# The first chunk made in four quarters, w1's upper half loaded in pieces on ScalarE's queue from the start, its low parts made by GpSimd

## The diff under test

The first chunk's x1 is made in four quarters of 128 columns, each of three items of 6, 6 and 5 tiles. Quarter 0 is made ahead of the units, the other three between them. The second half of w1, before one transfer on the core's main queue behind the loads of the first half chunk, becomes four transfers on ScalarE's queue at the very start. ScalarE makes all of w1's high parts ahead of its first x1 quarter. The four upper low parts, before made by VectorE within the chunk, are made by GpSimd between the gathers of chunk 0 and those of chunk 1. The second transpose of x0 moves behind unit 8.

```diff
-HALF = NC // 2
 HALF_GATHERS = GATHERS // 2
-HALF_ITEMS = 5
-EXTRA = 2 * HALF_ITEMS - ITEMS
-HALF_RING = [(k + 2) % ZRING for k in range(2 * HALF_ITEMS)]
-
-
-FIRST_HALF_AFTER = {5: 5, 9: 6, 13: 7, 17: 8, 22: 9}
-FIRST_ITEM_AFTER = {41: 0, 43: 1, 45: 2, 47: 3, 49: 4, 52: 5, 54: 6, 57: 7, 59: 8}
-FIRST_W1_AFTER = {0: (5,), 1: (6, 7)}
-FIRST_MAKE_HALF_AFTER = {0: 7, 1: 8, 2: 9}
-FIRST_MAKE_ITEM_AFTER = {9: (0, 1), 10: (2, 3), 11: (4, 5), 12: (6,), 13: (7, 8), 15: (9, 10, 11)}
-HALF_X1_AFTER = 6
-
-
-def half_tiles(k):
-
-    r = k % HALF_ITEMS
-    return [T0 - 1] if r == 0 else list(range(2 * QT * (r - 1), 2 * QT * r))
+PARTS = ((0, 6), (6, 12), (12, T0))
+PART_TILES = NC * QT // P
+QUARTER_ITEMS = NQ * len(PARTS)
+EXTRA = QUARTER_ITEMS - ITEMS
+QUARTER_RING = [k % ZRING for k in range(QUARTER_ITEMS)]
+
+
+FIRST_QUARTER_AFTER = {5: 3, 9: 4, 11: 5, 17: 6, 20: 7, 23: 8, 27: 9, 30: 10, 33: 11}
+FIRST_ITEM_AFTER = {42: 0, 45: 1, 46: 2, 49: 3, 50: 4, 53: 5, 54: 6, 57: 7, 59: 8}
+FIRST_X0T_AFTER = 8
+FIRST_COPY_X0T_AFTER = 2
+FIRST_MAKE_QUARTER_AFTER = {0: (3,), 1: (4, 5), 2: (6,), 3: (7,), 4: (8,), 5: (9,), 6: (10,), 7: (11,)}
+FIRST_MAKE_ITEM_AFTER = {9: (0,), 10: (1, 2), 11: (3, 4), 12: (5, 6), 13: (7, 8), 15: (9, 10, 11)}
+QUARTER_X1_AFTER = {2: 1, 5: 2, 8: 3}
+
+
+def part_tiles(k):
+
+    return list(range(*PARTS[k % len(PARTS)]))
 
...
-            def load_w1(half):
-                h = FIELDS // 2
-                sp.dma_start(w1_raw[:, half * h:(half + 1) * h, :], w1[:, half * h:(half + 1) * h, :])\
-                    .then_inc(w1_loaded[half], 16)
-
-            load_w1(0)
+            h = FIELDS // 2
+            sp.dma_start(w1_raw[:, 0:h, :], w1[:, 0:h, :]).then_inc(w1_loaded, 16)
...
-            def load_half(m):
-
-                cols = slice(m * HALF, (m + 1) * HALF)
-                for s2 in range(2):
-                    sp.dma_start(xi[s2 * FIELDS:(s2 + 1) * FIELDS, 0, cols], x0_first[m][0:FIELDS, :])\
-                        .then_inc(xi_loaded[0] if m else xi_first_loaded, 16)
-                for k in range(m * HALF_ITEMS, (m + 1) * HALF_ITEMS):
-                    tiles = half_tiles(k)
+            def load_quarter(q):
+
+                if q < NQ - 1:
+                    sp.dma_start(xi[:, 0, q * P:(q + 1) * P], x0_first[q]).then_inc(xi_first_loaded[q], 16)
...
+                for k in range(q * len(PARTS), (q + 1) * len(PARTS)):
+                    tiles = part_tiles(k)
                     if k >= ZRING:
                         sp.wait_ge(z_ready, k - ZRING + 1)
                     for s2 in range(2):
-                        first = x0_first[m][T0 * s2 + tiles[0]:T0 * s2 + tiles[0] + FIELDS, :]
-                        src = bass.AP(first.tensor, first.offset, [[HALF, FIELDS], [1, len(tiles) * HALF]])
-                        sp.dma_start(xs_half[s2 * FIELDS:(s2 + 1) * FIELDS, HALF_RING[k], 0:len(tiles), :]
-                                     .rearrange("p t n -> p (t n)"), src).then_inc(xs_loaded[HALF_RING[k]], 16)
+                        first = x0_first[q][T0 * s2 + tiles[0]:T0 * s2 + tiles[0] + FIELDS, :]
+                        src = bass.AP(first.tensor, first.offset, [[P, FIELDS], [1, len(tiles) * P]])
+                        sp.dma_start(xs_part[s2 * FIELDS:(s2 + 1) * FIELDS, QUARTER_RING[k], 0:len(tiles), :]
+                                     .rearrange("p t n -> p (t n)"), src).then_inc(xs_loaded[QUARTER_RING[k]], 16)
 
             sp.wait_ge(gathered_first, 16 * HALF_GATHERS)
-            store_half(0, 0, x0_first)
+            store_quarter(0, 0, x0_first[0])
+            store_quarter(0, 1, x0_first[1])
             sp.wait_ge(x0_stored[0], 32)
-            load_half(0)
-            load_w1(1)
+            load_quarter(0)
+            load_quarter(1)
             sp.dma_start(b1_sb[:], b1_row.to_broadcast([P, H])).then_inc(b1_loaded, 16)
             sp.wait_ge(gathered[0], slot_gathers(0, 1))
-            store_half(0, 1, x0_first)
+            store_quarter(0, 2, x0_first[2])
+            store_quarter(0, 3, x0_first[3])
             sp.wait_ge(x0_stored[0], 64)
-            load_half(1)
+            load_quarter(2)
...
+            def make_w1l_high(p):
+                fs = slice(p * FIELDS // W1P, (p + 1) * FIELDS // W1P)
+                pool.wait_ge(w1h_ready, p + 1)
+                nc.gpsimd.tensor_tensor(w1l[:, fs, :], w1_raw[:, fs, :], w1h[:, fs, :].bitcast(F32), ALU.subtract)\
+                    .then_inc(w1l_high_ready, 1)
+
             gather(0, 1, 0, first=True)
+            for p in range(W1P // 2, W1P):
+                make_w1l_high(p)
             gather(1, 2, 1)
             pool.wait_ge(b1_loaded, 16)
             gather(2, 3, 2, fold_after={7: 0}, fold=lambda q: fold(0, 0, q))
...
             act.dma_start(const_sb[:], consts).then_inc(const_loaded, 16)
             act.dma_start(params_sb[:], params).then_inc(params_loaded, 16)
+            for p in range(W1P // 2, W1P):
+                fs = slice(p * FIELDS // W1P, (p + 1) * FIELDS // W1P)
+                act.dma_start(w1_raw[:, fs, :], w1[:, fs, :]).then_inc(w1_high_loaded[p - W1P // 2], 16)
...
                 fs = slice(p * FIELDS // W1P, (p + 1) * FIELDS // W1P)
-                act.wait_ge(w1_loaded[2 * p // W1P], 16)
+                act.wait_ge(w1_loaded if p < W1P // 2 else w1_high_loaded[p - W1P // 2], 16)
                 nc.scalar.activation(w1h[:, fs, :], w1_raw[:, fs, :], ACT.Copy).then_inc(w1h_ready, 1)
...
-            def make_half_x1(m, ready):
-
-                cols = slice(m * HALF, (m + 1) * HALF)
-                act.wait_ge(z_used, (m + 1) * HALF_ITEMS)
-                nc.scalar.activation(x1h[:, 0, cols], half_ps[m], ACT.Identity, bias=bias[:, 0:1])\
-                    .then_inc(ready, 1)
+            def make_quarter_x1(q):
+
+                act.wait_ge(z_used, (q + 1) * len(PARTS))
+                nc.scalar.activation(x1h[:, 0, q * P:(q + 1) * P], quarter_ps[q], ACT.Identity, bias=bias[:, 0:1])\
+                    .then_inc(x1_first_ready if q < NQ - 1 else x1_ready, 1)
 
             act.wait_ge(x0t_first_done, 1)
             nc.scalar.activation(x0t_sb[:, 0, 0, :], x0t_ps, ACT.Copy).then_inc(x0t_first_ready, 1)
-            make_half_x1(0, x1_first_ready)
-            make_w1h(W1P // 2)
-            act.wait_ge(x0t_done, 1)
-            nc.scalar.activation(x0t_sb[:, 0, 1, :], x0t_ps, ACT.Copy).then_inc(x0t_ready, 1)
+            for p in range(W1P // 2, W1P):
+                make_w1h(p)
+            make_quarter_x1(0)
...
-                    if k == 0:
-                        for p in FIRST_W1_AFTER.get(j, ()):
-                            make_w1h(p)
-                    if k == 0 and j == HALF_X1_AFTER - 1:
-                        make_half_x1(1, x1_ready)
+                    if k == 0 and j in QUARTER_X1_AFTER:
+                        make_quarter_x1(QUARTER_X1_AFTER[j])
+                    if k == 0 and j == FIRST_COPY_X0T_AFTER:
+                        act.wait_ge(x0t_done, 1)
+                        nc.scalar.activation(x0t_sb[:, 0, 1, :], x0t_ps, ACT.Copy).then_inc(x0t_ready, 1)
...
-            def make_half_item(k):
-
-                if k == 0:
-                    dve.wait_ge(xi_first_loaded, 32)
-                if k == HALF_ITEMS:
-                    dve.wait_ge(xi_loaded[0], 32)
-                s = HALF_RING[k]
-                dve.wait_ge(xs_loaded[s], 32 * (HALF_RING[:k].count(s) + 1))
+            def make_quarter_item(k):
+
+                q, s, tiles = k // len(PARTS), QUARTER_RING[k], len(part_tiles(k))
+                if k % len(PARTS) == 0:
+                    dve.wait_ge(xi_first_loaded[q] if q < NQ - 1 else xi_loaded[0], 16 if q < NQ - 1 else 32)
+                dve.wait_ge(xs_loaded[s], 32 * (k // ZRING + 1))
                 if k >= ZRING:
                     dve.wait_ge(z_used, k - ZRING + 1)
-                tiles = len(half_tiles(k))
-                m = k // HALF_ITEMS
-                nc.vector.tensor_tensor(z_half[:, s, 0:tiles, :],
-                                        xi[:, 0, m * HALF:(m + 1) * HALF].unsqueeze(1).to_broadcast([P, tiles, HALF]),
-                                        xs_half[:, s, 0:tiles, :], ALU.mult).then_inc(z_ready, 1)
-
-            def split_half_x1(m, ready, split, summed):
-
-                cols = slice(m * HALF, (m + 1) * HALF)
-                dve.wait_ge(ready, 1)
-                nc.vector.scalar_tensor_tensor(out=x1l[:, 0, cols], in0=half_ps[m], scalar=bias[:, 0:1],
-                                               in1=x1h[:, 0, cols].bitcast(F32), op0=ALU.add, op1=ALU.subtract)\
-                    .then_inc(split, 1)
-                nc.vector.tensor_reduce(sums[:, 0, m * CB // 2:(m + 1) * CB // 2],
-                                        half_ps[m].rearrange("p (b d) -> p b d", d=DIM),
-                                        AX_X, ALU.add).then_inc(summed, 1)
+                nc.vector.tensor_tensor(z_part[:, s, 0:tiles, :],
```

(148 more changed lines are left out.)

## The computation

```python
e = jnp.stack([tbl_0[ids[:, 0]], ..., tbl_63[ids[:, 63]]], axis=1)      # 512 x 64 x 16
x_vec, outs = e, []
for W, b in ((W0, b0), (W1, b1), (W2, b2)):                             # 128 outputs each
    z = jnp.einsum('bhd,bfd->bhfd', x_vec, e)
    B, h, f, d = z.shape
    z = z.reshape(B, h * f, d)
    x_vec = jnp.einsum('oc,bcd->bod', W, z) + b[None, :, None]
    outs.append(x_vec.sum(axis=2))
h = jnp.concatenate([jnp.concatenate(outs, axis=1), dense_ctx], axis=1)
h = jnp.maximum(h @ W_top1 + b_top1, 0.0)
h = jnp.maximum(h @ W_top2 + b_top2, 0.0)
return h @ W_top3
```

## Baseline

| what | value |
| --- | --- |
| median of three launches | 1139.37 us |
| the profiled launch's own time / its span | 1141.91 us / 1140.1 us |
| TensorE matmul busy | 1098.9 us, 96% |
| ScalarE, VectorE busy | 904.8 us, 79%; 855.8 us, 75% |
| GpSimd busy | 683.7 us, 60% |
| GpSimd busy in the first four of 40 slices | 70%, 80%, 80%, 80% |
| granted TensorE clock, mean | 0.996 of full speed |

### Its profile

The page is one execution under the profiler, slowest core; times in us unless marked ns, Lnnn a source line. Parts: engine busy times, 40 slices in busy tenths (PEclk is TensorE's granted clock), DMA queues, the critical chain, the costliest instruction groups (busy, mean ns, idle before and its releaser), DMA issues. The chain is left out here.

```text
span 1140.1 us, 17525 instructions
## 1 busy us (share of the span) xinstructions
PE 1098.9 (96%) x4518; PEld 767.0 (67%) x4518; DVE 855.8 (75%) x1508; ACT 904.8 (79%) x3242; POOL 683.7 (60%) x612
## 2 busy tenths in 40 slices
PE   1899999999999999999999999999999999999999
PEld 0675576676767767666667867666676876666746
DVE  3596989788885678888786577888787577878950
ACT  1586788888986689898988589888888678889942
POOL 7888988876675447768584365858676422333320
PEclk9999999999999999999999999999999999999989
DMA  6736333324334333333334523333343523312020
GB/s 224 196 93 154 96 89 80 90 70 102 99 101 125 101 86 77 86 78 89 89 102 108 141 76 87 76 86 77 86 113 85 164 61 84 83 29 86 1 110 1
DMA packets 53496, 107.82 MB, mean 95 GB/s; under 512 B 11505, under 2 KB 25201, under 8 KB 52498
## 3 DMA queue, kind: packets, MB, share of 16 engines
q1 hardware_dynamic: 36994, 87.71, 28.9%
q10 hardware_dynamic: 8208, 16.86, 4.7%
q0 software_dynamic: 8192, 2.11, 2.0%
HBM read 102.44 MB, written 4.20 MB: 94 GB/s over the span
## 5 line engine op out<-in xcount | busy, mean ns | idle before, releaser
L532 ACT ACTIVATE batch_sb<-y_act_ps,x0t_sb 128x128 f32<-128x128 f32 x3040 | 814.9, 437 | 145.6 <-PE y_act_ps L869 140.4
L416 POOL TENSOR_TENSOR acc<-acc 128x768 f32<-128x768 f32 (+2 forms) x192 | 247.1, 1287 | 332.6 <-DVE acc L736 290.8
L709 DVE SCALAR_TENSOR_TENSOR batch_sb<-y_dve_ps,x0t_sb,batch_sb 128x128 f32<-128x128 f32 x1024 | 286.9, 342 | 193.7 <-PE y_dve_ps L869 188.4
L402 POOL DMA_INDIRECT xg<-in_table,rows_chunk x256 | 337.8, 1319 | 71.2 <-issue 64.1
L865 PE MATMUL y_act_ps<-w1h,x1h 128*128 128x512 f32 x768 | 350.2, 456 | 7.4 <-DVE x1l L651 3.4
L869 PE MATMUL y_act_ps<-w1h,x1l 128*128 128x512 f32 x768 | 301.7, 393 | 0.0
L867 PE MATMUL y_act_ps<-w1l,x1h 128*128 128x512 f32 x768 | 300.4, 391 | 0.0
L772 PE MATMUL acc<-z,w_sb 128*128 128x512 f32 x510 | 241.5, 593 | 1.9 <-DVE z L642 1.9
L736 DVE TENSOR_TENSOR acc<-acc,batch_sb 128x1536 f32<-128x1536 f32 x120 | 213.4, 1778 | 7.4 <-ACT batch_sb L532 0.6
L865 PEld LDWEIGHTS y_act_ps<-w1h,x1h 128*128 128x128 f32 x768 | 144.5, 188 | 77.4 <-ACT batch_sb L532 27.6
L867 PEld LDWEIGHTS y_act_ps<-w1l,x1h 128*128 128x128 f32 x768 | 144.8, 189 | 47.7 <-issue 24.0
(11 more groups left out here) (82 smaller groups left out, 628.4 us busy)
## 6 DMA issues: line engine op xcount, KB each, us to landing
xs<-x_scratch SPq DMA_DIRECT2D x256, 256.0 KB, 3.9
w_sb<-in_w ACTq DMA_DIRECT2D x52, 256.0 KB, 3.9
g_sb<-in_w SPq DMA_DIRECT2D x2, 2048.0 KB, 11.3
xg<-in_table,rows_chunk POOLq DMA_INDIRECT x256, 5.5
x_scratch<-xg SPq DMA_DIRECT2D x64, 64.0 KB
xi<-x_scratch SPq DMA_DIRECT2D x30, 128.0 KB, 2.8
xs<-x_scratch SPq DMA_DIRECT2D x30, 128.0 KB, 2.8
batch_sb<-in_w ACTq DMA_DIRECT2D x3, 1024.0 KB, 6.9
```

Of the source, the lines that this page charges most:

```text
L402: nc.gpsimd.indirect_dma_start(out=xg[:, s, j * DIM:(j + 1) * DIM], out_offset=None, in_=table, in_offset=bass.IndirectOffsetOnAxis(ap=row ...
L416: nc.gpsimd.tensor_tensor(acc[:, par, 0:width, :], acc[:, par, 0:width, :], acc[:, par, width:2 * width, :], ALU.add).then_inc(folded, 1)
L532: last = nc.scalar.activation(batch_sb[:, b, i, n * H:(n + 1) * H], y_act_ps[i][:, n * H:(n + 1) * H], ACT.Copy, scale=scale_of(par, q, f))
L709: last = nc.vector.scalar_tensor_tensor(out=slot, in0=y_dve_ps[j % 2][:, n * H:(n + 1) * H], scalar=scale_of(par, q, f), in1=slot, op0=ALU ...
```

## Expected

TensorE bounds the kernel in the mean, but GpSimd closes the first chunk: 10 us more, 6 back, so chunk 1 starts about 4 us later and this stays to the end, from 1139.37 us to 1143 us, range 1132 to 1151 us.

## On the chip

The kernel now needs 0.83% more time.

Five launches of the changed kernel took 1145.42 us in the median (1145.16 to 1147.97), five of the kernel before 1135.18 us (1133.77 to 1139.53). The ratio is 1.0083, with a 95% interval from 1.0056 to 1.0109: slower by 0.8%. The forecast started from 1139.37 us, the median of the first three of these launches of the kernel before; the five together have 1135.18 us. The profiled launch took 1147.97 us, the longest of the five, and its span is 1146.2 us.

A forecast was written before the change was run, and what follows sets the result against it.

The forecast's parts named there:

- slower as the second likeliest case: Whole kernel: slower by over 0.5%, chance 0.37, against 0.43 for within 0.5% and 0.2 for faster by over 0.5%.
- The first unit starts near 31 us.: Start of the first chunk: a quarter's last product comes some 7 us earlier, so the first unit moves from 38.08 us.
- GpSimd's chain of gathers and folds closes the first chunk, 4 us later.: End of the first chunk: GpSimd gets 10 us more work and wins 6 back, so chunk 1 starts about 4 us later.
- 10 were forecast: GpSimd ahead of chunk 1's gathers: four subtractions of 1024 columns at 2.5 us each add 10 us.
- The fold of group 0, forecast to come later: GpSimd in the first chunk: this fold, which ended at 81.44 us, comes later, and VectorE's group 2 waits for it.
- The time that GpSimd wins back: GpSimd's gathers and folds: 5 to 7 us given back, as VectorE loses 5 us of subtractions and is quieter while waiting.
- Narrow matmuls cost 4 to 5 us more.: TensorE inside the first chunk: three quarters of narrow matmuls cost some 4 to 5 us more than one half did.

## Looking back

### Why the time fell into the range, and the reasons did not hold

The kernel went from 1135.2 to 1145.4 us. The prediction was 1143 us with a range from 1132 to 1151 us and slower as the second likeliest case. That the number was near is luck in good part. It was meant as 4 us more than 1139.4 us, and the change cost 10.2 us: 4.2 us of the nearness come from a start that was too high by that much. Of its reasons one held in its number, one fell in its mechanism, and one had the wrong sign.

In what follows, a unit is three matmuls of 512 columns of the second layer, of which a chunk has 64; an item is one VectorE product with the matmuls that use it; a fold is GpSimd's adding up of a group of VectorE's sums. The start of chunk 1's first unit closes the first chunk.

**The main cause.** The slowdown has two parts that the runs separate, and a rest. First, GpSimd's four subtractions of 1024 columns run back to back from 25.67 to 34.90 us, and VectorE's first product, with two SBUF inputs, stands through all of them: 9.72 us instead of 0.94. With the first chunk left in halves, early loads and GpSimd's subtractions took 1139.6 us, and the same kernel with those subtractions on VectorE 1136.5 us, which is the time of before (ratios to before of 1.0046 and 0.9990). So they cost 3 to 6 us. Chunk 1 starts 4.9 us apart in the two (118.92 and 114.05 us), and the launches at a mean clock of 1.0 do not overlap (1138.8 to 1140.2 and 1132.9 to 1136.4 us). Second, the later places of chunk 1's items: the changed kernel with the old places took 1141.9 us, 3.5 us less. Here too the launches at a mean clock of 1.0 do not overlap (1145.2 to 1146.0 and 1140.3 to 1142.7 us).

The rest, 2.3 us between this kernel of 1141.9 and that of 1139.6 us in halves, stays open. It is within the intervals of the two ratios (1.0064 and 1.0046, each within 0.0024), and the traces don't place it in the first chunk: with quarters the first unit starts 6.9 us earlier (42.37 against 49.28), the chunk behind it is 7.1 us longer, and chunk 1 starts at 119.15 against 118.92 us. So making the first chunk in quarters gained nothing by itself and lost next to nothing there. The two traces part later, where both kernels run the same program (70.07 and 70.91 us against 69.03 and 69.37 between the x1 splits of two pairs of later chunks).

**"The first unit starts near 31 us."** This failed, with the wrong sign: the change started it at 43.62 us, against 38.08 before. That a quarter has half the transfers and half the columns, and brings the first unit 7 us forward, was right as far as it went. With the low parts on VectorE and the old places it started at 34.65 us, although the gathers came 3 us later. The forecast left out that GpSimd would hold VectorE's products in just the stretch in which they are the path, and that the early loads of w1 delay the gathers: VectorE's first sum, which waits for them, began at 18.67 us instead of 15.82, and at 18.79 with the early loads alone.

**"GpSimd's chain of gathers and folds closes the first chunk, 4 us later."** This step failed too. Before, it was so: VectorE waited 4.50 us for the fold of group 1, and TensorE 3.17 us for the split behind it. After, that fold was done at 108.65 us, 1.8 us earlier than before, although GpSimd had 9.23 us more to do (10 were forecast), and VectorE's addition came at 119.11 us without waiting. The fold of group 0, forecast to come later, was done at 80.66 us instead of 81.44. The time that GpSimd wins back was put at 6 us; it was 11. The gathers of chunk 0 ended at 25.65 us instead of 28.10, and those of chunk 1 took 23 us (37.06 to 59.87) instead of 30 (28.72 to 58.38). That VectorE was held, waiting, or had fewer subtractions beside them fits this; which of them did how much was not tested. What was mis-seen is who pays: two engines that hold each other pass the loss on, and here VectorE got it, at the head of the path.

**"Narrow matmuls cost 4 to 5 us more."** The number held, but narrowness is not what it measures. The nine quarter items inside the chunk took 13.2 us of TensorE (1.60, 1.60, 1.28, 1.50, 1.50, 1.27, 1.50, 1.60, 1.38), the five of the half before 8.4 us (0.70, 1.99 and three of 1.89). But three quarters have 384 columns and a half has 256; at the old price a column these would take 12.5 us. So some 4.2 of the 4.9 us are work that moved from ahead of the first unit into the chunk, and 0.7 us the narrower matmuls. A record of 128 columns took 0.13 us, one of 256 columns 0.24 us.

**What the prediction did not look at: the places of chunk 1's items.** In the changed kernel each pair of products is made behind a batch (VectorE's scaling of four results) and wanted two units later. VectorE needs 1.1 us for the batch and 1.2 us for the first product, TensorE 1.4 us for two units; so it waits 1.03 us at each pair, three times, and 2.42 us where a product meets a fold (4.54 us for two). Behind the last wait the granted clock fell, 0.94 in the mean of the last 16 units, and an item of four matmul records took 3.54 us instead of 1.98. The rows of the diff that moved these places said so much, had they been set against the durations.

**Why the parts don't add up.** Freeing the first product brought the first unit 7.7 us earlier, but the whole kernel only 1.1 us with the new places and 0.7 us with the old ones (1141.9 to 1141.2). With the new places, 3.5 us of the 7.7 are lost inside the chunk. The trace shows TensorE waiting 4.9 us for quarter products that stand behind VectorE's own late subtractions, where it waited 1.5 us in the changed kernel, and 2.83 us instead of 2.42 behind two products that take 4.94 us beside a fold. The other 4.2 us reach chunk 1's start and are lost at the far end: there the granted clock fell, and the last stretch of the launch took 101.5 us instead of 96.5. Every launch of that kernel had a mean clock of 0.997 or less, every one of the changed kernel 0.999 or more; whether the edit brings that about or the clock does it by itself was not tested. With the old places all 7.7 us and 1.1 more are lost inside the chunk. In the first chunk of the former kernel VectorE is busy 77% and GpSimd 76% of the time, and they hold each other. Which of the collisions would have to go for the start to count was not tried.

The Trainium skill states the rule behind the first cause on its page SBUF — State Buffer, section SBUF: two separate sides: VectorE and GpSimd have a pair of ports in common, which is an exclusive lock, against a VectorE instruction with two SBUF inputs too, and the loser fully blocks. The trace agrees, and goes further: the page speaks of the whole instruction that came first, and here VectorE stood through two (5.41 us) and through four (9.72 us) instructions of GpSimd that followed each other. Of the price, the Trainium skill says on its page GPSIMD Engine Reference, in the section Engine selection, that two-input elementwise work is about twice as slow on GpSimd; the rows here agree, 2.35 us for a subtraction on GpSimd and 1.22 us for the same on VectorE.

One caution on the numbers. Within one kernel launches differ by up to 8 us with the granted clock of the launch: the kernel in halves with early loads and GpSimd's subtractions took 1138.8 to 1140.2 us at a mean clock of 1.0 and 1147.3 us at 0.994. Parts below 2.5 us, the 0.7, 1.1 and 2.3 us above among them, are not told apart from nothing.

### What to carry to other kernels

Before moving elementwise work with SBUF inputs to GpSimd, look at what VectorE has to do in the same microseconds, and not only at whether GpSimd has room: a run of such instructions holds VectorE's two-input instructions until its end (9.72 us instead of 0.94 here), and at the head of a serial path that delays everything behind it. Splitting the first tile finer also moves work behind the start: here the start came 6.9 us earlier and the chunk became 7.1 us longer. Every later item that moves with it needs its place checked against the producer: a product that is made two units before it is wanted costs a wait each time. An earlier start counts only if nothing between it and the next joint is bound by something else; trace a marker behind the joint (here chunk 1's first unit) before believing the gain.

### What the runs showed of the hardware that I had not expected

- A VectorE product with two SBUF inputs of 128x768 took 0.96 us alone, 5.41 us beside two and 9.72 us beside four GpSimd subtractions back to back. Between those it did not get in. Put singly between gathers, each subtraction held at most one instruction of VectorE, by about 2.4 us (3.55 instead of 1.21, 3.44 instead of 0.95).
- GpSimd was not slowed in turn there: its four subtractions took 2.34 to 2.36 us each beside the waiting product. Elsewhere it was: the first three steps of the folds of groups 0 and 1 took from 3.59 to 5.73 us over the nine traces, and a gather of 0.94 us took 5.80 us where VectorE had subtractions, a product and an addition back to back.
- The granted clock fell below full in the stretch around 100 to 120 us in each kernel in which TensorE had waited 2.42 us or more at one place there (3.17 us in the kernel before, 3.16 with the early loads alone, 2.42, 2.44, 2.59 and 2.83 in four others), and in none of the three whose longest wait there was 1.35 us or less. Six against three cases, seen and not tested by itself. It is no rule for other places: near 50 us three kernels waited 2.92 to 2.94 us and kept the full clock, while behind a wait of 3.32 us that ended at 43.27 us it went to its lower level (0.50) and an item took 2.93 us instead of 1.60.
- In some launches the clock also fell some 44 us from the end while TensorE was busy: with all low parts on VectorE it was 0.59, 0.50 and 0.63 in three stretches of 4 us. In four of the nine traces it fell there; the last stretch, from the split of the last chunk's x1 to the end, then took 98.1 to 101.5 us, and 96.4 to 96.5 us in the other five. What sets this off stays open.
